# Eight-layer transformer chain: norms of queries and keys from the same matmuls as rows, sums of exponentials on VectorE, and other queue orders

### Which function is being tuned?

```python
def l2norm(t):
    return t / jnp.maximum(jnp.linalg.norm(t, axis=-1, keepdims=True), 1e-12)

def attn_layer(x, Wqkv, qs, ksc, Wo):
    b, n, _ = x.shape                       # n = 256 tokens, width 128
    q, k, v = (sh(t) for t in jnp.split(x @ Wqkv, 3, -1))   # 16 heads of 64
    q = l2norm(q) * qs
    k = l2norm(k) * ksc
    q = q * cos * scale + rotate_half(q) * sin * scale
    k = k * cos / scale + rotate_half(k) * sin / scale
    out = local_attention(q, k, v)
    return out.transpose(0, 2, 1, 3).reshape(b, n, INNER) @ Wo

def local_attention(q, k, v):               # windows of 32, keys of this and the last window
    sim = jnp.einsum('bhwie,bhwje->bhwij', bq, bk2) * QK_SCALE
    sim = jnp.where(mask, -jnp.finfo(sim.dtype).max, sim)
    attn = jax.nn.softmax(sim, -1)
    return jnp.einsum('bhwij,bhwje->bhwie', attn, bv2)

for i in range(6):
    x = attn_layer(shift_tokens(x), ...) + x
    x = ffn_layer(shift_tokens(x), ...) + x
```

### Which lines change?

The squares of queries and keys go through one matmul for each head: 256 columns, queries first, with the ones as weights, so that both norms come as rows. ScalarE's Ln and Exp take 256 columns instead of 132. The query norms lie in `kn` beside the key norms; VectorE transposes them in blocks of 32 x 32 into `tq` and takes one column of each block, with a minimum against a constant. ScalarE's exponentials no longer write their sums; VectorE adds the 4 x 64 exponentials in one operation ahead of the reciprocal. The orders of the queues of all engines are new, in the local layers and in the two attention blocks (the orders of the blocks are left out below).

```diff
-        kn = sb("kn", [P, QUADS, WIN + S + 8])
+        kn = sb("kn", [P, QUADS, HALF + WIN + S])
+        tq = sb("tq", [P, 3, HALF])
...
-        rl = sb("rl", [P, 2, HALF + 4])
+        rl = sb("rl", [P, 2, 2 * HALF])
...
-        def norm_columns(n):
-
-            return (4 * DH + HALF, 4 * DH) if place(n)[1] else (4 * DH, 4 * DH + 4)
+        def queries_and_keys(n):
+
+            l, j, g = place(n)
+            x = kn[:, g, 0:HALF]
+            return bass.AP(x.tensor, x.offset, [x.ap[0], [HALF + WIN + j * HALF, 2], [1, HALF]])
...
-        TOP = 4 * DH + HALF + 4
+        TOP = 4 * DH
...
-                p, (queries, keys) = n % 2, norm_columns(n)
+                p = n % 2
                 e.wait_ge(s_sq, n + 1)
                 if n >= 2:
                     e.wait_ge(s_exp, n - 1)
-                for u in range(4):
-                    for c, r, q in HEADS:
-                        a = c * HALF + u * WIN
-                        e.matmul(PS[q, B_ITEM[p], queries + u:queries + u + 1], sq[r, p, a:a + WIN],
-                                 ONES[r, r.start:r.start + 1], start=True, stop=True)
+                squared = sq[:, p, :].rearrange("p (i c n) -> p c i n", i=2, c=2)
                 for c, r, q in HEADS:
-                    i = e.matmul(PS[q, B_ITEM[p], keys:keys + HALF], ONES[r, r.start:r.start + WIN],
-                                 sq[r, p, (2 + c) * HALF:(3 + c) * HALF], start=True, stop=True)
+                    i = e.matmul(PS[q, B_ITEM[p], 4 * DH:4 * DH + 2 * HALF].rearrange("p (i n) -> p i n", i=2),
+                                 ONES[r, r.start:r.start + WIN], squared[r, c, :, :], start=True, stop=True)
                 i.then_inc(s_ssq, 1)
...
+                if f % 2 == 0:
+                    e.wait_ge(s_wf[l % 2], 48 * (l // 2 + 1))
+                e.wait_ge(f_h, f + 1)
...
-                (down, 1, -2), (values, 4, -3), (project, 4, 0), (scores, 4, -1), (half_centre, 1, 0),
-                (project, 4, 1), (project_v, 4, 0), (project, 4, 2), (norms, 4, 0), (norms, 4, 1),
-                (half_variance, 1, 0), (values, 4, -2), (scores, 4, 0), (project_out, 4, -3), (early, 8, 0),
-                (values, 4, -1), (scores, 4, 1), (project_out, 4, -2), (project_out, 4, -1), (norms, 4, 2),
-                (early, 8, 1), (centre, 1, -1), (project, 4, 3), (early, 8, 2), (variance, 1, -1),
-                (early, 8, 3), (early, 8, 4), (project_v, 4, 2), (early, 8, 5), (scores, 4, 2),
-                (values, 4, 0), (gate, 1, -1), (hidden, 1, -1), (norms, 4, 3), (project_out, 4, 0),
-                (early, 8, 6), (early, 8, 7)],
+                (project, 4, 0), (scores, 4, -1), (half_centre, 1, 0), (project_v, 4, 0),
+                (half_variance, 1, 0), (project, 4, 1), (project_out, 4, -3), (project, 4, 2),
+                (norms, 4, 0), (values, 4, -2), (early, 8, 0), (norms, 4, 1), (scores, 4, 0), (early, 8, 1),
+                (early, 8, 2), (values, 4, -1), (scores, 4, 1), (project_out, 4, -2), (project_out, 4, -1),
+                (early, 8, 3), (early, 8, 4), (norms, 4, 2), (centre, 1, -1), (project, 4, 3),
+                (variance, 1, -1), (early, 8, 5), (early, 8, 6), (project_v, 4, 2), (scores, 4, 2),
+                (values, 4, 0), (gate, 1, -1), (hidden, 1, -1), (early, 8, 7), (norms, 4, 3),
+                (project_out, 4, 0), (down, 1, -1), (values, 4, 1)],
...
-                (l, j, g), p, at = place(n), n % 2, min(norm_columns(n))
+                p = n % 2
                 e.wait_ge(s_ssq, n + 1)
-                e.activation(rl[:, p, :], PS[:, B_ITEM[p], at:at + HALF + 4], ACT.Ln, bias=KC[:, 0:1],
+                e.activation(rl[:, p, :], PS[:, B_ITEM[p], 4 * DH:4 * DH + 2 * HALF], ACT.Ln, bias=KC[:, 0:1],
                              scale=NSCALE).then_inc(s_ln, 1)
                 e.wait_ge(s_ln, n + 1)
                 if n >= 4:
 
                     e.wait_ge(s_tk, n - 3)
-                if n >= 8:
-                    e.wait_ge(s_rq, n - 7)
-                to = WIN + j * (HALF + 4) - 4
-                e.activation(kn[:, g, to:to + HALF + 4], rl[:, p, :], ACT.Exp, bias=KC[:, 1:2],
-                             scale=-0.5).then_inc(s_rn, 1)
+                    e.wait_ge(s_tq, n - 3)
+                e.activation(queries_and_keys(n), rl[:, p, :].rearrange("p (i n) -> p i n", i=2), ACT.Exp,
+                             bias=KC[:, 1:2], scale=-0.5).then_inc(s_rn, 1)
...
-                                     ACT.Exp, bias=nb[:, p, u:u + 1], scale=rq[:, n % 4, u:u + 1],
-                                     accum_out=sm[:, p, u:u + 1])
+                                     ACT.Exp, bias=nb[:, p, u:u + 1], scale=rq[:, n % 4, u:u + 1])
...
-                (norms, 4, -1), (exps_high, 4, -2), (evac, 4, -3), (squares, 4, 0), (half_square, 1, 0),
-                (exps_low, 4, -1), (exps_high, 4, -1), (half_deviation, 1, 0), (squares, 4, 1),
-                (evac_v, 4, 0), (norms, 4, 0), (evac, 4, -2), (squares, 4, 2), (norms, 4, 1), (evac, 4, -1),
-                (exps_low, 4, 0), (exps_high, 4, 0), (evac_early, 8, -2), (evac_early, 8, -1),
-                (exps_low, 4, 1), (exps_high, 4, 1), (evac_early, 8, 0), (spread, 1, -1), (norms, 4, 2),
-                (evac_early, 8, 1), (evac_early, 8, 2), (deviation, 1, -1), (evac_early, 8, 3),
-                (squares, 4, 3), (evac_v, 4, 2), (gate_table, 1, -1), (evac, 4, 0), (evac_early, 8, 4),
-                (evac_early, 8, 5), (gates, 1, -1), (exps_low, 4, 2)],
+                (squares, 4, 0), (exps_low, 4, -1), (half_deviation, 1, 0), (exps_high, 4, -1),
+                (evac_v, 4, 0), (squares, 4, 1), (norms, 4, 0), (evac_early, 8, 0), (evac, 4, -2),
+                (evac_early, 8, 1), (norms, 4, 1), (evac_early, 8, 2), (squares, 4, 2), (evac, 4, -1),
+                (exps_low, 4, 0), (exps_high, 4, 0), (evac_early, 8, 3), (exps_low, 4, 1),
+                (exps_high, 4, 1), (spread, 1, -1), (evac_early, 8, 4), (norms, 4, 2), (deviation, 1, -1),
+                (squares, 4, 3), (evac_v, 4, 2), (gate_table, 1, -1), (evac_early, 8, 5), (evac, 4, 0),
+                (gates, 1, -1), (evac_early, 8, 6), (evac_early, 8, 7), (norms, 4, 3), (exps_low, 4, 2),
+                (exps_high, 4, 2), (evac, 4, 1), (half_square, 1, 1)],
...
-                at = WIN + S if j else WIN - 8
-                e.tensor_reduce(rq[:, n % 4, :], kn[:, g, at:at + 8].rearrange("p (i u) -> p u i", i=2),
+                p = n % 2
+                if n >= 2:
+                    e.wait_ge(s_rq, n - 1)
+                e.transpose(tq[:, p, :], kn[:, g, 0:HALF]).then_inc(s_tq, 1)
+                e.wait_ge(s_tq, n + 1)
+                e.tensor_reduce(rq[:, n % 4, :],
+                                tq[:, p:3:2 - p, :].rearrange("p i (u k) -> p u i k", u=4)[:, :, :, 0],
                                 AX.X, ALU.min).then_inc(s_rq, 1)
...
-                e.scalar_tensor_tensor(out=found, in0=windows(kn[:, g, j * HALF:j * HALF + WIN + HALF]), scalar=LARGEST,
+                e.scalar_tensor_tensor(out=found, in0=windows(kn[:, g, (1 + j) * HALF:(2 + j) * HALF + WIN]), scalar=LARGEST,
...
+                e.tensor_reduce(sm[:, p, 0:4], pe_[:, p, 0:4 * DH].rearrange("p (u k) -> p u k", u=4),
+                                AX.X, ALU.add).then_inc(s_sm, 1)
+                e.wait_ge(s_sm, n + 1)
...
-                (join, 2, -1), (join, 2, 0), (sums, 4, -2), (partners, 4, 0), (maxima, 4, -1),
-                (rotary, 4, 0), (partners, 4, 1), (turn, 4, -2), (quantize, 7, 1), (rotary, 4, 1),
-                (sums, 4, -1), (partners, 4, 2), (half_apply, 1, 0), (turn, 4, -1), (quantize, 7, 2),
-                (query_norms, 4, 0), (maxima, 4, 0), (weights_behind, 1, -2), (query_norms, 4, 1),
-                (maxima, 4, 1), (quantize, 7, 3), (middle, 1, -1), (sums, 4, 0), (rotary, 4, 2),
-                (weights_before, 1, -1), (turn, 4, 0), (partners, 4, 3), (query_norms, 4, 2),
-                (quantize, 7, 4), (sums, 4, 1), (normed, 1, -1), (maxima, 4, 2), (quantize, 7, 5),
-                (quantize, 7, 6), (turn, 4, 1), (rotary, 4, 3), (gated, 1, -1), (finish, 1, -1),
-                (weights_between, 1, -1), (quantize, 7, 7), (query_norms, 4, 3)],
+                (quantize, 7, 0), (weights_between, 1, -2), (finish, 1, -2), (weights_behind, 1, -2),
+                (join, 2, -1), (join, 2, 0), (query_norms, 4, -1), (sums, 4, -2), (partners, 4, 0),
+                (maxima, 4, -1), (quantize, 7, 1), (rotary, 4, 0), (turn, 4, -2), (half_apply, 1, 0),
+                (partners, 4, 1), (sums, 4, -1), (quantize, 7, 2), (rotary, 4, 1), (partners, 4, 2),
+                (query_norms, 4, 0), (turn, 4, -1), (quantize, 7, 3), (maxima, 4, 0), (quantize, 7, 4),
+                (query_norms, 4, 1), (maxima, 4, 1), (middle, 1, -1), (sums, 4, 0), (rotary, 4, 2),
+                (weights_before, 1, -1), (quantize, 7, 5), (partners, 4, 3), (sums, 4, 1), (quantize, 7, 6),
```

(91 more changed lines are left out.)

5 lines of the change are left out of this document (removed).

### Where does the old version spend its time?

How to read it: one execution, slowest core, us unless ns; L and a number is a source line. 1 busy time by engine, 2 the same in 40 slices (tenths; PEclk the granted TensorE clock), 3 DMA queues, 4 the chain that set the end, 5 groups by cost and what they waited for, 6 DMA issues and landing times.

```text
span 414.2 us, 19013 instructions; the slowest of 8 cores (404.8 to 414.2 us)
## 1 busy us (share of the span) xinstructions
PE 361.2 (87%) x7897; PEld 295.7 (71%) x7897; DVE 276.8 (67%) x825; ACT 285.5 (69%) x906; POOL 210.5 (51%) x245
## 2 busy tenths in 40 slices
PE   6799997899969897989889986999898998697885
PEld 5567676778858786777768875888787897465564
DVE  1578716676747776676757665676666764899576
ACT  2188834788858887787788966888888864375451
POOL 1135617775755766484757575476556200267100
PEclk8699999999989999999999998999999999899999
DMA  6994015000061004300150005100000000000000
GB/s 135 318 335 164 2 33 172 7 3 3 3 207 54 3 3 157 106 3 5 37 201 25 6 3 206 54 5 3 5 5 3 4 2 2 1 2 0 2 2 13
DMA packets 10480, 23.74 MB, mean 57 GB/s; under 512 B 1086, under 2 KB 8476, under 8 KB 9628
## 3 DMA queue, kind: packets, MB, share of 16 engines
q1 hardware_dynamic: 10396, 22.54, 17.1%
HBM read 22.40 MB, written 0.13 MB: 54 GB/s over the span
## 4 chain that ended last, share of the span: by engine, by line
PE 59%; ACT 14%; DVE 12%; issue 9%; DMA 2%; POOL 2%; SPq 1%; DVEq 0%; ACTq 0%; POOLq 0%
PE PS L493 10%; PE PS L574 7%; ACT SH L723 6%; PE PS L587 4%; PE PS L548 4%; PE PS L528 3%; PE PS L1060 3%; PE PS L515 3%; PE PS L1088 3%; PE PS L612 3%; PE PS L625 3%; PE PS L531 2%; PE PS L1076 2%; PE PS L634 2%; DMA MAT<-in_mats 2%
## 5 line engine op out<-in xcount | busy, mean ns | idle before, releaser
L723 ACT ACTIVATE SH<-PS,nb,rq 128x64 f32<-128x64 f32 x192 | 75.1, 401 | 10.2 <-DVE nb L841 10.1
L984 POOL TENSOR_TENSOR qk<-t,rt 128x512 f32<-128x512 f32 x48 | 61.4, 1279 | 17.2 <-DVE t L814 15.8
L994 POOL TENSOR_TENSOR SH<-SH,rs 128x256 f32<-128x256 f32 x48 | 29.5, 614 | 76.1 <-DVE rs L850 75.9
L974 POOL TENSOR_TENSOR rt<-rt,LT 128x512 f32<-128x512 f32 x48 | 61.1, 1273 | 5.1 <-DVE rt L804 5.1
L493 PE MATMUL PS<-XS,WL 128*128 128x128 f32 x384 | 54.0, 284 | 2.7 <-DVE XS L917 1.1
L493 PEld LDWEIGHTS PS<-XS,WL 128*128 128x128 f32 x384 | 46.5, 191 | 7.4 <-DVE t L814 2.8
L574 PE MATMUL PS<-lpt,lv 32*64 32x64 f32 (+1 forms) x1728 | 36.6, 222 | 12.7 <-issue 9.4
L574 PEld LDWEIGHTS PS<-lpt,lv 32*64 32x64 f32 x1728 | 31.2, 134 | 19.9 <-issue 16.9
L685 ACT ACTIVATE sq<-PS 128x512 f32<-128x512 f32 x48 | 28.5, 593 | 15.9 <-DVE rt L804 15.9
L814 DVE TENSOR_TENSOR t<-PS,LT 128x512 f32<-128x512 f32 x48 | 32.6, 680 | 8.5 <-ACT sq L685 8.2
L723 ACT ACTIVATION_READ_ACCUMULATOR SH<-PS,nb,rq 128x1 f32 x192 | 38.3, 199 | 0.0
(11 more groups left out here) (200 smaller groups left out, 830.9 us busy)
## 6 DMA issues: line engine op xcount, KB each, us to landing
WL<-in_wl SPq DMA_DIRECT2D x6, 2048.0 KB, 9.5
WB<-in_w SPq DMA_DIRECT2D x8, 512.0 KB, 8.2
W<-in_f SPq DMA_DIRECT2D x6, 341.0 KB
WM<-in_wmod SPq DMA_DIRECT2D x2, 384.0 KB, 7.0
W<-in_f SPq DMA_DIRECT2D x6, 128.0 KB
TAB<-in_tabs SPq DMA_DIRECT2D x1, 512.0 KB, 8.1
WG<-in_wgu SPq DMA_DIRECT2D x2, 128.0 KB, 7.3
W<-in_f SPq DMA_DIRECT2D x6, 42.5 KB
```

Source lines behind the costliest of these rows:

```text
L723: x = e.activation(pe_[:, p, u * DH:(u + 1) * DH], PS[:, B_ITEM[n % 2], u * DH:(u + 1) * DH], ACT.Exp, bias=nb[:, p, u:u + 1], scale=rq[:, ...
L974: e.tensor_tensor(x, x, table, ALU.mult).then_inc(s_t2, 1)
L984: e.tensor_tensor(qk[:, :, 2 * g:2 * g + 2, WIN + j * HALF:WIN + (j + 1) * HALF], *(x[:, p, :].rearrange("p (i c n) -> p i c n", i=2, c=2) ...
L994: e.tensor_tensor(pn[:, p, 0:256].rearrange("p (g k) -> p g k", g=4), pe_[:, p, 0:256].rearrange("p (g k) -> p g k", g=4), rs[:, p, 0:4].u ...
```

### How fast was the old version?

| | before |
|---|---|
| time, median of 3 runs | 419.04 us (416.19 to 436.53) |
| the profiled execution: time, span | 416.44 us, 414.2 us |
| spans of the 8 cores | 404.8 to 414.2 us |
| busy: PE, PEld | 361.2 us (87%), 295.7 us (71%) |
| busy: ACT, DVE, POOL | 285.5 us (69%), 276.8 us (67%), 210.5 us (51%) |
| chain that ended last | PE 59%, ACT 14%, DVE 12%, issue 9% |

### What was expected?

TensorE was taken to bound the local layers; 6 us from its own work plus 4 from ScalarE's relief minus 2 for VectorE gave 8 us off about 417.5, so 409.5 us, 400 to 420 in 8 of 10 cases.

### Faster or slower?

The kernel now needs 4.1% less time.

The changed kernel takes 402.25 us (median of 4 runs, 399.19 to 403.51) beside 417.62 us of the kernel before (median of 4, 416.13 to 436.53): ratio 0.9585, 95% interval 0.9538 to 0.9632. By the medians that is 15 us less, by the ratio 17. Any of these kernels now and then runs in a slower state, with a lower granted clock on one die, and here the medians are over all executions, the ratios over the undisturbed ones alone, so the ratios are the figures to compare.

What follows compares the result with a forecast made beforehand.

Steps and rivals of the forecast that it cites:

- TensorE's own work: Local layers: query-norm products go, key-norm products carry 256 columns; 0.1 to 0.15 us less per item, 5 to 7 us over 48.
- the idle time that goes: Local layers: ScalarE's relief, 10 us in all, is only partly on the path, as TensorE sometimes waits for it; 4 us gained.
- little idle time: Local layers: TensorE, busy 45.59 of 50 us, bounds the kernel; its own work and the little idle left to it count.
- ScalarE was forecast 0.2 us less an item: Local layers: accumulator reads go, saving 0.4 us an item; Ln and Exp on 256 columns cost about 0.1 us more each.
- VectorE 0.6 us more: Local layers: an added transpose and sum take some 0.6 us per item; VectorE goes from 70% to 82% busy, still under TensorE.
- The 2 us charged for VectorE's longer queue: Local layers: sums stand ahead of GpSimd's division, the transpose ahead of the scale the exponentials need; 2 us lost.
- the rival in which VectorE holds TensorE up by 1 us a round: Twelve local rounds: delayed rotary products and divisions idle TensorE 1 us more each, giving 422 us; no separate chance stated.
- The new orders: Engine queues: the new orders could be worth a few microseconds either way; none counted.

### Why the prediction had the direction but half of the gain

The forecast was 409.5 us, 8 us less than before. Measured were 402.25 us (kernel before: 417.62 us), ratio 0.9585 (0.9538 to 0.9632), which is 17 us less. An item below is a quad of heads for half of the tokens of a layer; there are 48, and nine of the rounds in the profiles hold 36 of them.

**The main cause.** The sixteen one-column matmuls that made the query norms of an item are gone, and with them 64 of TensorE's instructions. With norms as rows alone, in the old orders and with the old accumulator, the kernel took 400.4 us (ratio 0.9554), so this one part carries all of the gain. It acts in two ways. TensorE is busy 6 to 7 us less in nine of the rounds (182.1 us before, 175.9 us). And its waits for the issue of instructions, about 15 us in those rounds and up to 4.0 us long, are nearly gone: 1.7 us are left. Putting the columns back into the changed kernel brought it to 422.2 us (ratio 1.0054), with 17 us of such waits.

**The waits are late instructions, and the weight loads make most of them late.** In the kernel before, each of the nine stalls of over 0.7 us in the local layers ended 1.2 to 1.5 us after a packet of the queue that brings instructions, and between one stall and the next lay whole multiples of 251 matmuls and weight loads. Ahead of the longest one that packet started 8.8 us after the last one, beside a 2 MB weight load, where 4.9 us is the mean. Two kernels with the same TensorE busy time in nine rounds (190.8 and 191.3 us), one with few long extra matmuls and one with many short ones, took 413.4 and 420.2 us (ratios 0.9923 and 1.0049, intervals apart); in those rounds 7.8 of the 8.3 us between them were idle time. With the old matmuls but only a thirty-second of each later 2 MB weight load, the waits for issue in the local layers fell from 17.1 to 6.7 us and the time to 0.9642 of the kernel before (0.952 to 0.9764). This fits what the traces show of the instruction queue: 63 packets with 1.03 MB before, 51 with 0.84 MB after, about 16 KB each, while TensorE's matmuls and weight loads went from 15,794 to 12,722. The Trainium skill, "Runtime: NRT & Kernel Launch", section "Instruction fetch mechanics", says that an engine's instructions are streamed by DMA in blocks of 16 KiB or 256 instructions; the trace agrees, as by that figure they would make 62 and 50 blocks (an estimate from the page). The page also says that the cost of crossing a block is mostly hidden. By count that holds even in the kernel before, where 9 of 51 packets in the local layers had a stall of over 0.7 us behind them, but these nine cost 15.0 us; in the changed kernel it was one, of 1.7 us. Some 3 to 7 us of waits for issue remained with the small loads, so the large loads are not the whole cause. That the rest comes from the rate at which TensorE uses its instructions up is likely but not shown, and how the two combine in a single stall stays open.

**After a stall TensorE is also slow.** In the 3.8 us behind the 4.0 us stall the granted clock was 0.56, for the most part 1.2 GHz instead of 2.4; six matmuls took 1.65 us there and 0.93 us in the run with small loads. The Trainium skill, "TensorE: Matmul & The Clock Gate", section "What's actually happening", has the clock at half speed after idle time; the trace agrees. This is why some of what looks like saved work is clock: with the same matmuls TensorE was busy 182.1 us in nine rounds before and 179.0 us with small loads, at a granted clock of 0.98 and 1.00.

**Step by step.** The prediction said that TensorE's own work would fall by 0.10 to 0.15 us an item, 5 to 7 us. By busy time it fell by 7.6 / 36 = 0.21 us in the changed kernel, 10 us over 48 items, but part of this is clock. Against the kernel with small loads, which has the old matmuls and few stalls (179.0 us), the kernels with norms as rows are 3.1 to 4.6 us less busy in 36 items, 4 to 6 us over 48. So this term was about right for the work itself, and the clock behind the stalls was missing beside it. The forecast put the idle time that goes at 4 us and explained it by waits for ScalarE. This step failed: the idle time of nine rounds fell from 21.7 to 9.75 us, and the waits for issue fell from 15.3 to 2.8 us. Waits for ScalarE did fall in the changed kernel, from 4.3 to 0.2 us, but the gain did not hang on them: with norms as rows alone they rose to 7.4 us, and the kernel took 400.4 us. That the 4 us are also about what the waits for ScalarE lost in the changed kernel is luck. The forecast had the "little idle time" in view but not what ended it, though the list of waits of the kernel before named it: five issue waits ahead of the values' matmuls, 9.4 us together.

**ScalarE and VectorE were sized well and mattered little.** ScalarE was forecast 0.2 us less an item and got 0.16 us; VectorE 0.6 us more and got 0.61 us. With the old orders the sums on VectorE added nothing that the times can tell (ratio 0.953, 0.947 to 0.9591, with them, and 0.9554, 0.9462 to 0.9646, without). With the new orders they do count: the accumulator back cost 11.5 us. So the new orders of the queues lean on a light ScalarE: with the accumulator back TensorE's waits for it rose from 0.2 to 6.9 us in nine rounds, its waits for issue from 2.8 to 6.1 us. The 2 us charged for VectorE's longer queue did not show, and the rival in which VectorE holds TensorE up by 1 us a round did not happen; TensorE waited 2.3 us for VectorE's transposes in nine rounds.

**The new orders gave nothing that the times can tell.** They were counted as zero. With the old operations they made the kernel slower, ratio 1.0179 (1.0087 to 1.0271). With the new operations the median is 402.3 us in the new orders and 398.9 us in the old, but the intervals of the ratios overlap (0.9538 to 0.9632, 0.947 to 0.9591), so this is read from the traces. The local layers, from their first input to their last output, are 1.4 us shorter in the new orders (259.6 against 261.0 us). The attention blocks are longer: the first ends at 66.4 us instead of 63.6, the second takes 75.7 instead of 70.2 us on the slowest cores (73.0 to 75.8 against 70.2 to 71.6 us over all eight). In the first block TensorE now stands still for 3 us, with scores queued that wait for VectorE's maxima, and then runs at half the clock. In the old orders projections fill this time; that they were ready here too is not shown. The changed kernel:

```profile
24.02 2.08 PE L1068 MATMUL PS<-qkT 64*128 64x256 f32 x8 [2.99 <-DVE mx L1241]
...
24.00:30.00 6.00, 5.97 (x22) 4.87 (x23) 3.12 (x13) 2.74 (x10) 2.51 (x2) 0.50 0.94 300
```

The same 6 us with the new operations in the old orders:

```profile
24.00:30.00 6.00, 5.34 (x38) 4.56 (x40) 4.79 (x21) 4.71 (x18) 1.89 (x1) 1.00 0.98 300
```

Both are the slowest core of their run. In the windows the first numbers are TensorE's busy time and matmuls: 5.97 us for 22 matmuls at a clock of 0.50, against 5.34 us for 38 at 1.00. The new operations with only the blocks' orders put back were not tried.

### What carries over to other kernels?

When a bottleneck engine is 90% busy, read what ended the other 10% before pricing a change to it: here waits put down to issue went with the number of instructions, not with their busy time. To tell whether such a wait is a late instruction, compare its end with the packets of the instruction queue, and count the instructions between two waits. Many one-column matmuls are then worth folding into a wide one that runs anyway, above all where large loads share the DMA engines with the instructions. Take a change of operations and a change of queue orders apart; here the operations gave 4.5%, and the orders nothing on top of them and a loss of 1.8% without them.

### What did the runs show of the hardware that was not expected?

TensorE stood still for up to 4.0 us on the slowest core of the kernel before (5.6 us on another, 5.2 us with the orders alone) waiting for nothing that the list of waits shows. In the one of 4.0 us the DMA engines were 0.96 busy with a weight load; other stalls of 1.2 to 1.7 us came at a DMA share of 0.00 to 0.03. All 40 stalls of over 0.8 us in the local layers of its eight cores ended 1.2 to 1.8 us after a 16 KB packet of the instruction queue, and on the slowest core whole multiples of 251 matmuls and weight loads lay between them. The two longest stalls of the kernel before (4.0 and 2.6 us) were paid for again through the clock: 0.56 and 0.51 in the stretches right behind them. The accumulator read of ScalarE lasts 198 ns but costs 0.08 us: an exponential starts 0.38 us after the one before it with the reads between them (seven took 2.69 us) and 0.30 us without (four took 1.29 us).
